# The first group's minima reach all partitions through a line in memory

### What is the reference?

```python
h = jnp.maximum(_layernorm(x, axis=-1), 0.0)
q = h @ Wq.T + bq;  k = key @ Wk.T + bk;  v = value @ Wv.T + bv
scores = jnp.einsum('nd,md->nm', q, k) / 64            # sqrt(4096)
adj_scores = scores * adj
adj_scores = jnp.where(jnp.abs(adj_scores) < 1e-05, -1e9, adj_scores)
prob = jax.nn.softmax(adj_scores, axis=-1)
out = x + (prob @ v) @ Wm.T + bm
```

### What was edited?

The first minimum no longer goes through the widening copy and the second set of transposes. Its 128x4 result is stored to a line of 512 numbers in device memory, in the order of the queries, and one transfer loads that line into a new SBUF tile on all 128 partitions. SyncE issues both between the loads of two pieces of the stream, and waits for the store before it issues the load. FIRST becomes 9, so that the first minimum is taken one pair earlier; the exponentials and what follows stand where they stood or one step later, VectorE takes the last minimum earlier, and the fading moves ahead with it. The tile of ones now lies in `sums`.

```diff
@@ -21,7 +21,7 @@
 C = N // CHUNK
 SUBS = CHUNK // P
 PAIRS = N // P // 2
-FIRST = 10
+FIRST = 9
 ITEM = KC * CHUNK
 HALF = ITEM // 2
 WM, WV, WQ, WK = range(4)
@@ -49,6 +49,8 @@
 
 
 def build(nc, x, opening, opening_rest, weights, stream, adj_chunks, vecs_in, bm, out):
+
+    low_line = nc.dram_tensor("low_line", (ROWS,), F32, kind="Internal").ap()
     with ExitStack() as ctx:
...
         row_bc = sb("row_bc", [P, ROWS])
+        first_low = sb("first_low", [P, ROWS])
         out_bias = sb("out_bias", [P, D])
         ident = sb("ident", [P, P])
-        ones = sb("ones", [P, P])
         ones_hi = sb("ones_hi", [P, P], F32R)
         vecs = sb("vecs", [P, 3, KC])
         steep_bias = sb("steep_bias", [P, 1])
@@ -80,6 +82,8 @@
         bq_bk_parts = sb("bq_bk_parts", [P, KC])
         row_low = sb("row_low", [P, T])
         row_sum = sb("row_sum", [P, T])
+
+        ones = sums[:, 0, 0:P]
         duo = [ctx.enter_context(nc.psum_tensor(f"duo{i}", [P, 2, 512], F32)) for i in range(2)]
         solo = [ctx.enter_context(nc.psum_tensor(f"solo{i}", [P, 512], F32)) for i in range(4)]
...
@@ -232,6 +236,13 @@
                     load_piece(s)
                     if s % 2 == 0 and 2 <= s // 2 - 2 < C:
                         load_adj(s // 2 - 2)
+                    if s == FIRST + 7:
+
+                        sp.wait_ge(low_known, 1)
+                        sp.dma_start(low_line.rearrange("(t p) -> p t", t=T), row_low[:, :],
+                                     allow_slow_non_contiguous=True).then_inc(low_lined, 16)
+                        sp.wait_ge(low_lined, 16)
+                        sp.dma_start(first_low[:, :], low_line.partition_broadcast(P)).then_inc(low_here, 16)
 
                 sp.wait_ge(masked, PAIRS)
                 sp.dma_start(rows[:, 0, :, :], x.rearrange("(t p) d -> p t d", p=P)).then_inc(x_again, 16)
@@ -334,8 +345,8 @@
                         last = nc.tensor.transpose(bank(to)[:, t * P:(t + 1) * P], low[:, t * P:(t + 1) * P], ident[:, :])
                     last.then_inc(low_turned, 1)
 
-                def spread_low(n, to, spread):
-                    pe.wait_ge(low_spread, n)
+                def spread_low(to, spread):
+                    pe.wait_ge(low_spread, 1)
                     for t in range(T):
                         last = nc.tensor.transpose(bank(to)[:, t * P:(t + 1) * P], spread[:, t * P:(t + 1) * P], ident[:, :])
                     last.then_inc(low_bc, 1)
@@ -350,8 +361,6 @@
                         pe.wait_ge(bias_lo, 1)
                         nc.tensor.matmul(bank(5), ones_hi[:, :], bias_split(0), start=True, stop=False)
                         nc.tensor.matmul(bank(5), ones_hi[:, :], bias_split(1), start=False, stop=True).then_inc(bias_ready, 1)
-                    if g == FIRST + 2:
-                        spread_low(1, 4, scores[:, 2 * PAIRS - 1, :])
                     score_block(g, 1).then_inc(pair_ready, 1)
                     if g == FIRST + 1:
                         turn_low(1, 6, scores[:, 2 * PAIRS - 2, :])
@@ -379,11 +388,11 @@
                             if g == FIRST and h == 0:
                                 pe.wait_ge(faded, d + 1)
                             last = block_times_values(2 * g + h, d, g == 0 and h == 0, False, g >= FIRST)
+                        if g == 6 and h == 0:
+                            pe.wait_ge(scored, PAIRS)
+                            turn_low(2, 2, lowest[:, 0, :])
                         if g == 6 and h == 1:
-                            pe.wait_ge(scored, PAIRS)
-                            turn_low(2, 2, scores[:, 0, :])
-                        if g == 7 and h == 0:
-                            spread_low(2, 1, scores[:, 1, :])
+                            spread_low(1, lowest[:, 1, :])
                     last.then_inc(p_used, 1)
 
...
@@ -508,12 +517,12 @@
                     if i >= 1:
                         if i + 1 < PAIRS:
                             seed(i + 1)
-                    if i >= FIRST + 4:
-                        prob_hi(i - FIRST - 4)
+                    if i >= FIRST + 5:
+                        prob_hi(i - FIRST - 5)
                     if i >= 1:
                         steepen(i - 1)
-                    if i >= FIRST + 3:
-                        exp_pair(i - FIRST - 3)
+                    if i >= FIRST + 4:
+                        exp_pair(i - FIRST - 4)
                     piece_to_hi(i + 4)
                     if i == 1:
                         act.wait_ge(qk_ready, KC)
@@ -524,15 +533,15 @@
                 for g in range(PAIRS):
                     if g + 2 < PAIRS:
                         prob_hi(g + 2)
-                    if g == 7:
-                        act.wait_ge(low_bc, 2)
+                    if PAIRS + g + 4 < PIECES:
+                        piece_to_hi(PAIRS + g + 4)
+                    if g == 6:
+                        act.wait_ge(low_bc, 1)
                         act.wait_ge(seeded, PAIRS)
                         nc.scalar.activation(row_bc[:, :], bank(1), ACT.Copy).then_inc(low_kept, 1)
                     if g + 3 < PAIRS:
                         exp_pair(g + 3)
-                    if PAIRS + g + 4 < PIECES:
-                        piece_to_hi(PAIRS + g + 4)
-                    if g == 8:
+                    if g == 7:
                         act.wait_ge(low_gap, 1)
                         nc.scalar.activation(row_bc[:, :], row_bc[:, :], ACT.Exp, scale=-1.0 / SCORE_DIV).then_inc(fade_ready, 1)
                 for k in range(KC):
@@ -631,8 +640,6 @@
                     c = g // 2
                     dve.wait_ge(pair_ready, g + 1)
                     dve.wait_ge(adj_in[c % 2], 16 * (c // 2 + 1))
-                    if g == PAIRS - 1:
-                        dve.wait_ge(low_bc, 1)
                     if 2 <= g < PAIRS - 1:
                         dve.wait_ge(masked, g - 1)
                     nc.vector.tensor_tensor(pair_of(g), duo[g % 2][:, :, :], rows[:, c % 2, 2 * (g % 2):2 * (g % 2) + 2, :],
@@ -656,20 +663,28 @@
                     dve.wait_ge(low_done, g + 1)
                     nc.vector.tensor_tensor(to, lowest[:, 0, :], lowest[:, 1, :], ALU.min).then_inc(low_joined, 1)
 
-                def low_of_rows(n, frm, to):
+                def low_of_rows(n, frm):
                     dve.wait_ge(low_turned, n)
-                    link(nc.vector.tensor_reduce(row_low[:, :], bank(frm).rearrange("p (t m) -> p t m", t=T), AX.X, ALU.min))
+                    if n == 2:
+                        dve.wait_ge(low_lined, 16)
+                    nc.vector.tensor_reduce(row_low[:, :], bank(frm).rearrange("p (t m) -> p t m", t=T), AX.X,
+                                            ALU.min).then_inc(low_known, 1)
+
+                def widen_low(to):
+                    dve.wait_ge(low_known, 2)
                     nc.vector.tensor_copy(to.rearrange("p (t m) -> p t m", t=T),
                                           row_low[:, :].unsqueeze(2).broadcast_to([P, T, P])).then_inc(low_spread, 1)
 
                 def shift(g):
-                    first = g < FIRST
-                    dve.wait_ge(low_bc, 1 if first else 2)
-                    if not first:
+                    dve.wait_ge(masked, g + 1)
+                    if g < FIRST:
+                        dve.wait_ge(low_here, 16)
+                        last = nc.vector.tensor_tensor(pair_of(g), pair_of(g), both(first_low[:, :]), ALU.subtract)
+                    else:
 
                         dve.wait_ge(low_kept, 1)
-                    dve.wait_ge(masked, g + 1)
-                    nc.vector.tensor_tensor(pair_of(g), pair_of(g), both(bank(4 if first else 1)), ALU.subtract).then_inc(shifted, 1)
+                        last = nc.vector.tensor_tensor(pair_of(g), pair_of(g), both(bank(1)), ALU.subtract)
+                    last.then_inc(shifted, 1)
 
                 def prob_lo(g):
                     dve.wait_ge(p_hi, g + 1)
@@ -706,13 +721,13 @@
                     if i >= 1:
                         with_adj(i - 1)
                     if i == FIRST + 2:
-                        low_of_rows(1, 6, scores[:, 2 * PAIRS - 1, :])
+                        low_of_rows(1, 6)
                     if i >= 2:
                         mask(i - 2)
-                        if i - 2 < FIRST:
+                        if i - 2 <= FIRST:
                             lower(i - 2)
-                    if i >= FIRST + 4:
-                        prob_lo(i - FIRST - 4)
+                    if i >= FIRST + 5:
+                        prob_lo(i - FIRST - 5)
                     if i == FIRST + 1:
                         join_low(FIRST - 1, scores[:, 2 * PAIRS - 2, :])
                     if i == 2:
@@ -722,8 +737,8 @@
                         dve.wait_ge(bias_ready, 1)
                         dve.wait_ge(bm_here, 16)
                         nc.vector.tensor_tensor(out_bias[:, :], bank(5), out_bias[:, :], ALU.add).then_inc(bias_added, 1)
```

(60 more changed lines are left out.)

### What did one profiled run look like?

The page is one execution under the profiler, slowest core; times in us unless marked ns, Lnnn a source line. Parts: engine busy times, 40 slices in busy tenths (PEclk is TensorE's granted clock), DMA queues, the critical chain, the costliest instruction groups (busy, mean ns, idle before and its releaser), DMA issues.

```text
span 235.3 us, 2736 instructions; the slowest of 8 cores (234.7 to 235.3 us)
## 1 busy us (share of the span) xinstructions
PE 227.8 (97%) x1008; PEld 185.8 (79%) x1008; DVE 193.5 (82%) x209; ACT 137.0 (58%) x154; POOL 1.8 (1%) x10
## 2 busy tenths in 40 slices
PE   3899999999999999999999999999999999999995
PEld 2548888888888888888888888888888888888884
DVE  0268979855989888889886969999997999998962
ACT  2058854828767777667699979756318855001300
POOL 3000000000000000000000000000000000000000
PEclk9999999999999999999999999999999999999999
DMA  4999995263837474564941232333522650000022
GB/s 114 293 313 314 248 269 194 89 178 101 260 104 252 106 253 137 220 205 157 262 118 63 89 93 89 89 91 102 163 95 89 95 175 0 0 0 0 3 88 90
DMA packets 10333, 32.95 MB, mean 140 GB/s; under 512 B 1232, under 2 KB 1872, under 8 KB 9296
## 3 DMA queue, kind: packets, MB, share of 16 engines
q1 hardware_dynamic: 10320, 32.78, 46.2%
HBM read 31.73 MB, written 1.05 MB: 139 GB/s over the span
## 4 chain that ended last, share of the span: by engine, by line
PE 94%; DMA 3%; SPq 1%; issue 0%; DVE 0%; DVEq 0%
PE duo L247 54%; PE solo L247 35%; DMA scores<-weights 3%; PE solo L266 3%; PE duo L285 1%; SPq L209 0%; DVE rows L820 0%; PE solo L401 0%; PE solo L340 0%; PE solo L334 0%; PE duo L340 0%; PE duo L334 0%; SPq L187 0%; SPq L190 0%; SPq L211 0%
## 5 line engine op out<-in xcount | busy, mean ns | idle before, releaser
L247 PE MATMUL duo<-hq,parts 128*128 128x512 f32 x480 | 112.3, 390 | 0.0
L247 PEld LDWEIGHTS duo<-hq,parts 128*128 128x128 f32 x480 | 89.9, 188 | 18.6
L247 PE MATMUL solo<-turned,parts 128*128 128x512 f32 x192 | 46.3, 389 | 0.0
L247 PEld LDWEIGHTS solo<-turned,parts 128*128 128x128 f32 x192 | 36.0, 188 | 7.6 <-issue 0.2
L552 DVE TENSOR_TENSOR parts<-raw,parts 128x1024 fp32r<-128x1024 f32 x32 | 38.9, 1217 | 0.0
L247 PE MATMUL solo<-hq,parts 128*128 128x512 f32 x144 | 35.3, 391 | 0.0
L429 ACT ACTIVATE parts<-raw 128x1024 fp32r<-128x1024 f32 x32 | 33.4, 1048 | 1.4 <-DMA raw<-stream 1.4
L247 PEld LDWEIGHTS solo<-hq,parts 128*128 128x128 f32 x144 | 26.9, 188 | 5.5
L638 DVE TENSOR_TENSOR scores<-duo,rows 128x1024 f32<-128x1024 f32 x16 | 19.6, 1224 | 11.6 <-PE duo L247 11.4
L434 ACT ACTIVATE duo<-row_bc 128x1024 f32<-128x1024 f32 x16 | 16.5, 1028 | 20.7 <-DVE scores L638 20.7
L446 ACT ACTIVATE scores<-scores 128x1024 f32<-128x1024 f32 x16 | 16.9, 1056 | 13.3 <-DVE scores L672 13.2
(11 more groups left out here) (102 smaller groups left out, 173.8 us busy)
## 6 DMA issues: line engine op xcount, KB each, us to landing
raw<-stream SPq DMA_DIRECT2D x32, 512.0 KB, 4.0
rows<-adj_chunks SPq DMA_DIRECT2D x8, 1024.0 KB, 7.2
scores<-weights SPq DMA_DIRECT2D x14, 256.0 KB, 9.1
rows<-x SPq DMA_DIRECT2D x4, 256.0 KB, 7.6
rows<-x SPq DMA_DIRECT2D x1, 1024.0 KB, 9.0
out<-rows SPq DMA_DIRECT2D x3, 256.0 KB, 2.1
scores<-opening SPq DMA_DIRECT2D x2, 192.0 KB, 3.0
out_bias<-bm SPq DMA_DIRECT2D x1, 256.0 KB, 15.8
```

What stands on the lines that cost most here:

```text
L247: last = nc.tensor.matmul(to, w(a), m(b), start=start and n == 0, stop=stop and n == len(PARTS) - 1, skip_group_check=seeds)
```

### What were the times without the change?

| | us |
|---|---|
| median of 3 runs | 237.09 (236.55 to 237.4) |
| the profiled execution's own time | 237.04 |
| its span (slowest core, core 1) | 235.3 |
| TensorE (PE) busy | 227.8 |
| VectorE (DVE) busy | 193.5 |
| ScalarE (ACT) busy | 137.0 |

### What was expected?

TensorE, busy 227.8 of 235.3 us, was taken to bound the kernel; 0.44 us of transposes and about 0.05 us of break gave -0.49 us, the memory trip little or no wait: 236.6 us, range 236.0 to 237.3.

### Faster or slower?

New time over old: 1.0745, so slower.

The kernel after takes 254.65 us (254.28 to 254.73), the kernel before 237.09 us; the ratio is 1.0745, with a 95% interval of 1.0733 to 1.0757. It is slower by 17.6 us.

The account below looks back on a forecast made before the run.

Parts of the forecast that it names:

- taking away four transposes is worth 0.49 us: TensorE's stream: four transposes spreading the first minimum, 0.44 us, plus the break they cause, about 0.05 us; sum -0.49 us.
- I estimate 2 to 3 us for each of these, some 5 together: First minimum's trip through memory: store with its wait, then broadcast load; little or no wait, judged from a 4.0 us piece.
- The time left for the trip, 7.2 us: From the first minimum known at 106.8 to the first shift, which ran at 113.96: 7.2 us for store, wait and load.
- as forecast: First minimum, FIRST at 9: reduction at about 106.1, 0.68 us long, so the minimum is known at 106.8.
- Even 2 us of lateness should stay hidden from TensorE: VectorE in the scores: a few tenths of idle time per pair and double-buffered scores hide even 2 us from TensorE.
- The strongest way to a slower end: Store crawls behind large transfers, trip some 12 us or more, TensorE waits 1.5: 238.3 us; slower by over 0.3%: 0.11.

### Why was the prediction wrong?

**The main cause.** The whole loss comes from one store: 512 numbers of 4 bytes, side by side in 2 KB of device memory, each written by itself. On the slowest core it was complete 18.5 us after its issue, though its packets had passed the DMA engines within 1.3 us of it. VectorE stood 18.9 us before the first subtraction of the first minimum (the first shift), and TensorE 15.1 us for want of a PSUM pair, which ScalarE seeds only when VectorE has freed it. On the cores where the store was complete sooner, in 8.3 to 11.5 us, the load of the line took 14.0 to 17.4 us instead, and VectorE stood as long (18.8 to 19.4 us on all cores). With the store left out and a load of the same shape kept, the kernel took 236.71 us, a ratio of 0.9986. With the same 512 writes 256 bytes apart it took 236.88 us and the store landed in 3.0 us at most; with only 128 of them, but side by side, the store still took up to 15.6 us and the kernel 248.92 us. So the time goes by how closely the small writes lie in memory, not by their number, their bytes or what is queued before them. That writes into one small block are taken one after the other would explain it, but isn't shown. No run changed which DMA engine writes which neighbour, or let one core store alone.

**TensorE bounds the kernel, and taking away four transposes is worth 0.49 us: consistent with the runs.** Without the store the gain was 0.0014 of 237.09 us, 0.3 us, with an interval of 0.07 to 0.6 us that holds the 0.49 and much else. TensorE had no wait in the scores.

**"I estimate 2 to 3 us for each of these, some 5 together", of the store and the load of the line: this is the step that failed.** The trip took 18.5 and 6.7 us, 25.2 together. The price was borrowed from the load of a 512 KB piece, which lands in 4.0 us. That is a load of 4 KB to a partition; nothing in the page before was a store of scattered 4-byte numbers, and a guess for an operation of a kind that no row shows should have had a wide range. The load was mis-sized too: 4.7 to 6.7 us with no store ahead of it. For its shape, one row of 2 KB to all partitions, the page before did have a row, a load issued at 17 us among the crowded opening loads:

```profile
out_bias<-bm SPq DMA_DIRECT2D x1, 256.0 KB, 15.8
```

The Trainium skill, "DMA: Bandwidth & Descriptors", section "Specifications", says that below 512 B the engine does a read-modify-write. If that had a fixed price for each write, all of the 4-byte writes would pay alike; the runs show that a small write alone isn't dear (3.0 us at most for 512 of them 256 bytes apart) and that many close together are (18.5 us). Updates of one block that have to follow one another would look like this; that this is what happens in the memory, no run here shows.

**The time left for the trip, 7.2 us: somewhat too long.** It was taken from the first shift of the kernel before. In the kernel after the minimum was known at 106.66 us, as forecast, but VectorE reached the shift at 113.10 (132.02 less the 18.92 of waiting), so 6.4 us were free. With the numbers 256 bytes apart the slowest core's store and load took 2.2 and 6.7 us, which is 8.9 us and late as well: without the slow store the change still gained nothing, 236.88 us for both kernels, each on the same chip.

**"Even 2 us of lateness should stay hidden from TensorE": right at 2 us, and little beyond.** With the numbers 16 bytes apart, two cores waited 1.96 and 1.97 us before the first shift and TensorE waited for nothing of it. With them 256 bytes apart, five cores waited 2.0 to 2.8 us; no seed was late, but TensorE waited 0.2 to 0.5 us for the final minimum, and these cores' spans are 234.9 to 235.1 us where the three that waited 1.1 to 1.3 us have 233.7. On the slowest core with the numbers 16 bytes apart the first shift waited 4.0 us, and TensorE 0.9 us for seeds and 0.5 us for the final minimum. In the kernel after, 18.9 us of waiting on VectorE became 15.1 us on TensorE: the double buffer hides 3.8 us once, and the rest passes through. The next pieces of the stream, which stand behind the trip in SyncE's program, were issued 19 us after the store; TensorE waited for no piece.

**The strongest way to a slower end, a 4-byte store that crawls behind the large transfers: the right operation, with the wrong mechanism and size.** It had a trip of 12 us and 1.5 us of waiting on TensorE. No packet moved during the store's last 16.5 us; the trip was twice as long, and each us beyond what the buffers hide counts fully.

**The clock was left out.** TensorE stood for 15.1 us; its granted clock fell from 1.00 to 0.50 and was still at 0.53 in the first 6.3 us of the work behind. The 48 matmuls there took 13.92 us instead of 10.9, so 3.0 us came on top of the wait. With the 0.5 us of the transposes taken off, 15.1 and 3.0 make the 17.6 us by which the kernel is slower.

### What carries over to other kernels?

Look at a transfer's shape on the side of memory before pricing it: 512 separate 4-byte writes were cheap 256 bytes apart (3.0 us at most) and ruinous side by side (18.7), and bytes and packet counts are the same in both. When data are turned on the way to memory, write runs (of 16 bytes: 3.1 us at most) or spread the numbers. And when a round trip is put on an engine that also frees buffers for the bottleneck, compare the slack with the worst case of the trip, not the usual one: beyond the slack every us is lost, and a stalled TensorE pays again with its clock (3.0 us here).

### What did the runs show of the hardware?

- A store of 512 separate 4-byte numbers, side by side, had its packets through the DMA engines in 0.6 us and was complete only 17.2 us later; in the last 16.5 us of it nothing else moved on that core either.
- The time to landing of 4-byte writes side by side hardly depends on how many there are: 128 took up to 15.6 us, 256 up to 17.3, 512 up to 18.7. Sixteen bytes apart, 512 took up to 4.8; 256 bytes apart, up to 3.0. Runs of 16 bytes, 128 of them side by side, took up to 3.1.
- The cores go in pairs (0 and 1, 2 and 3, and so on): where all of the numbers or one column of them were stored side by side, one core of each pair had its store in 7.1 to 11.5 us and the other in 13.1 to 18.7. With half of the numbers it was 12.7 and 17.3 us in one pair and 8.2 and 16.9 in another, and 17.1 and 13.5 in cores 0 and 1, which came late. This looks like two cores that share something and are served one after the other; that wasn't tried by itself.
- In the kernel after, the core that had its store early then waited 14.0 to 17.4 us for its load of the line, which came at about the same time as its partner's. With one column of 128 numbers stored side by side, core 0's load of another tensor, the bias bm, took 11.5 us, where the other cores' took 4.7 to 5.9. Why reads are held up in some cases and not in others stays open.
